# Weight preparation of two FFNs: from GpSimd to VectorE, at other places, and W1 behind a semaphore of its own

### Which function is being tuned?

```python
def _sparse_ternary_linear(x, W, b, sparsity):        # phase B, W1 and W2 192 <-> 768
    absW = jnp.abs(W)
    scale, thresh = jnp.mean(absW), jnp.quantile(absW, sparsity)
    q = jnp.sign(W) * (absW > thresh)
    return jnp.einsum('bnd,hd->bnh', x, q * scale) + b

def _quant_w(w, alpha_w):                             # phase C, w1 and w2
    return round_pass(jnp.clip(w / alpha_w[:, None], QN, QP))
def _quant_act(x, alpha_a):
    a = alpha_a.mean()
    return round_pass(jnp.clip(x / a, QN, QP))
```

### Which lines change?

In phase B the four loads of W1, already first in the list, get a semaphore of their own, and VectorE waits for these alone before it makes W1 ternary. W2 is made ternary on VectorE, behind the statistics of couple 2. In phase C's weights, the scales of w2 and w1, the means and the levels are made on VectorE in the last steps of phase B, and VectorE quantizes w1 and w2: two operations ahead of its first tile and four behind tile 2, where the means and levels were. GpSimd does none of it any more.

```diff
             def first_weights():
-                dve.wait_ge(constants, 16 * len(loads))
+                dve.wait_ge(w1_loaded, 16 * len(w1_loads))
...
-            def second_weights():          # on GpSimd, behind couple 1
-                prep_p.begin(pool)
-                pool.wait_ge(late_constants, 16 * len(late_loads))
-                pool.wait_ge(thresholds, 1)
-                prep_p.mark(nc.gpsimd.memset(w2_c[:, :, D:D + 1], 1.0))
-                prep_p.mark(ts(w2_low[:], w2[:], th[:, 5:6], None, ALU.is_lt))
-                prep_p.wait(pool)
-                prep_p.link(pool, ts(w2[:], w2[:], th[:, 3:4], None, ALU.is_gt))
-                tt(w2[:], w2[:], w2_low[:], ALU.subtract).then_inc(w2_ternary, 1)
...
-            def scale_gamma2():
+            def second_ternary():          # on VectorE
                 dve.wait_ge(late_constants, 16 * len(late_loads))
+                prep(nc.vector.memset(w2_c[:, :, D:D + 1], 1.0))
                 ts(gb2[:, 0, :], gb2[:, 0, :], scale[:, 1:2], None, ALU.mult).then_inc(thresholds, 1)
+                prep(ts(w2_low[:], w2[:], th[:, 5:6], None, ALU.is_lt))
+                stt(w2[:].rearrange("p a b -> p (a b)"), w2[:].rearrange("p a b -> p (a b)"), th[:, 3:4],
+                    w2_low[:].rearrange("p a b -> p (a b)"), ALU.is_gt, ALU.subtract).then_inc(w2_ternary, 1)
+            def invert_second():
+                nc.vector.reciprocal(W.inv_w2[:], W.alpha_w2[:]).then_inc(W.inverted, 1)
...
+            def prepare_levels():          # what prepare_ffn() did, without the mean of alpha_a1
...
+            def invert_first():
+                nc.vector.reciprocal(W.inv_w1[:], W.alpha_w1[:]).then_inc(W.inverted, 1)
...
+                if s0 and isinstance(s0[0], int) and s0[0] == 2:
+                    second_ternary()
+                if s3 and isinstance(s3[0], int) and s3[0] == COUPLES - 2:
+                    invert_second()
+                if s3 and isinstance(s3[0], int) and s3[0] == COUPLES - 1:
+                    prepare_levels()
+                if s3 and isinstance(s3[0], int) and s3[0] == COUPLES:
+                    invert_first()
...
-            def quantize(step):            # phase C, on GpSimd, six steps behind tiles 4 to 9
...
-            def invert_scales():
-                nc.vector.reciprocal(inv_w1[:], alpha_w1[:])
-                nc.vector.reciprocal(inv_w2[:], alpha_w2[:]).then_inc(inverted, 1)
...
-            def prepare_ffn():
...
+            def quantize_first():          # phase C, on VectorE
+                dve.wait_ge(W.inverted, 2)
+                prep_v.link(dve, tt(w1[:], w1[:], inv_w1[:].unsqueeze(1).broadcast_to([KP, KT, HID]), ALU.mult))
+                prep_v.link(dve, ts(w1[:], w1[:], QN, QP, ALU.max, ALU.min))
+            def quantize_second():
+                ts(q1[:], w1[:], ROUND, -ROUND, ALU.add, ALU.add).then_inc(weights_ready, 1)
+                prep_v.link(dve, tt(w2[:], w2[:], inv_w2[:].unsqueeze(1).broadcast_to([128, HJ, D]), ALU.mult))
+                prep_v.link(dve, ts(w2[:], w2[:], QN, QP, ALU.max, ALU.min))
+                ts(q2[:], w2[:], ROUND, -ROUND, ALU.add, ALU.add).then_inc(weights_ready, 1)
...
                         if isinstance(n, int) and n == 2:
-                            prepare_ffn()
+                            quantize_second()
...
+            quantize_first()
             scale_bias()
-            invert_scales()
             pipeline(dve, COUPLES, 6, body)
```

More of the change, by code:

```diff
@@ L1235, in phase_b @@
         late_constants = s("late_constants_loaded")
+        w1_loaded = s("w1_loaded")
         prep_v = Steps(s("prepare_on_vector"))
@@ L1268, in phase_b @@
         dst_t = dst.rearrange("i n d -> (i n) d").rearrange("(t c p) d -> t p c d", p=128, c=2)
-        loads = [
+        w1_loads = [
             (w1[0:KP, 0], t["f_w1"][:, 0]), (w1[KP:128, 0], t["f_w1"][0:128 - KP, 1]),
             (w1[0:KB, 1], t["f_w1"][128 - KP:KP, 1]), (w1[KB:128, 1], t["f_w1"][128 - KP:KP, 1]),
+        ]
+        loads = [
             (ident[:], t["ident"]),
@@ L1299, in body @@
                         with nc.allow_non_contiguous_dma(reason="small vectors by row"):
+                            for to, of in w1_loads:
+                                sp.dma_start(to, of).then_inc(w1_loaded, 16)
                             for to, of in loads:
@@ L1475, in body @@
                     last.then_inc(r_ready, 1)
-                    if isinstance(n, int) and n == 1:
-                        second_weights()
             pipeline(pool, COUPLES, 6, body)
@@ new lines, in _ @@
+            W, of_w = weights, weights.steps
+            def invert_second():
+                dve.wait_ge(W.loaded, 16 * len(W.loads))
+                nc.vector.reciprocal(W.inv_w2[:], W.alpha_w2[:]).then_inc(W.inverted, 1)
+                dve.wait_ge(W.inverted, 1)
+                of_w.begin(dve)
+                means = W.means
+                of_w.link(dve, nc.vector.tensor_reduce(means[:, 0:1], W.alpha_a1[:], X, ALU.add))
+                of_w.link(dve, ts(means[:, 0:1], means[:, 0:1], 1.0 / D, None, ALU.mult))
@@ new lines, in prepare_levels @@
+            def prepare_levels():
+                means, levels = W.means, W.levels
+                of_w.link(dve, nc.vector.tensor_reduce(means[:, 1:2], W.alpha_a2[:], X, ALU.add))
+                of_w.link(dve, ts(means[:, 1:2], means[:, 1:2], 1.0 / HID, None, ALU.mult))
+                of_w.link(dve, nc.vector.reciprocal(means[:, 2:4], means[:, 0:2]))
+                of_w.mark(ts(levels[:, 0:1], means[:, 1:2], QP, None, ALU.mult))
+                of_w.mark(ts(levels[:, 1:2], means[:, 1:2], QN, None, ALU.mult))
+                of_w.mark(ts(W.inv_a1[:], eps[:], 0.0, means[:, 2:3], ALU.mult, ALU.add))
+                of_w.mark(ts(W.cols[:, 0, :], W.cols[:, 0, :], means[:, 0:1], None, ALU.mult))
+                of_w.wait(dve)
+                of_w.mark(tt(levels[:, 2:3], levels[:, 0:1], levels[:, 1:2], ALU.max))
+                of_w.link(dve, ts(W.alpha_w2[:], W.alpha_w2[:], means[:, 1:2], None, ALU.mult))
+                of_w.link(dve, tt(levels[:, 1:2], levels[:, 0:1], levels[:, 1:2], ALU.min))
+                of_w.mark(ts(levels[:, 0:1], levels[:, 2:3], 10.0, None, ALU.min))
+                of_w.mark(ts(levels[:, 1:2], levels[:, 1:2], -10.0, None, ALU.max))
+                nc.vector.tensor_copy(W.ident_h[:], W.ident[:]).then_inc(W.prepped, 1)
@@ L1591, in _ @@
             normalise(1, 0)
-            scale_gamma2()
             pipeline(dve, COUPLES, 6, body)
@@ L1617, in __init__ @@
         self.b2 = sb("b2", [128, D])
+        self.inv_w1 = sb("inv_w1", [KP, HID])
+        self.inv_w2 = sb("inv_w2", [128, D])
+        self.means = sb("means", [128, 4])
+        self.levels = sb("levels", [128, 3])
+        self.inv_a1 = sb("inv_a1", [128, 2])
+        self.ident_h = sb("ident_h", [128, 128], BF16)
+        self.steps = Steps(sem("c_weights_steps_on_vector"))
+        self.inverted = sem("c_weight_scales_inverted")
+        self.prepped = sem("c_weights_prepared")
         self.loaded = sem("c_weights_loaded")
@@ L1652, in phase_c @@
                                                                     W.alpha_a2, W.cols, W.b2)
+        ident_h, inv_w1, inv_w2, means, levels, inv_a1 = W.ident_h, W.inv_w1, W.inv_w2, W.means, W.levels, W.inv_a1
         power = sb("power", [128, 2])
@@ L1674, in phase_c @@
         h_mid = sb("h_mid", [128, 2, 2, D])
-        ident_h = sb("ident_h", [128, 128], BF16)
-        inv_w1 = sb("inv_w1", [KP, HID])
-        inv_w2 = sb("inv_w2", [128, D])
         q1 = sb("q1", [KP, KT, HID], BF16)
         q2 = sb("q2", [128, HJ, D], BF16)
-        means = sb("means", [128, 4])
-        levels = sb("levels", [128, 3])
-        inv_a1 = sb("inv_a1", [128, 2])
         f_stats = sb("f_stats", [128, 2, 6])
@@ L1742, in phase_c @@
         prep_v = Steps(s("ffn_prepare_on_vector"))
-        prep_p = Steps(s("ffn_prepare_on_gpsimd"))
-        inverted = s("ffn_scales_inverted")
-        f_prepped = s("ffn_prepared_on_vector")
         weights_ready = s("ffn_weights_quantized")
@@ L2021, in body @@
                         if isinstance(n, int) and n == 1:
-                            act.wait_ge(f_prepped, 1)
+                            act.wait_ge(W.prepped, 1)
                         if not (isinstance(n, int) and n <= 2):
@@ L2047, in _ @@
             pool.wait_ge(v_preset, 2)
-            def quantize(step):
[L2051 to L2059, removed]
             def body(*d):
@@ L2109, in body @@
                         tt(h_new[:, p], o[:], f_hb[:, p], ALU.add).then_inc(hn_ready, 1)
-                    if s0 and isinstance(s0[0], int) and 4 <= s0[0] < 10:
-                        quantize(s0[0] - 4)
             pipeline(pool, COUPLES, 6, body)
@@ L2121, in scale_bias @@
                 ts(b_qk[:, 0, :], b_qk[:, 0, :], DH ** -0.5, None, ALU.mult).then_inc(prepped, 1)
-            def invert_scales():
```

(5 more changed lines are left out.)

### What did one profiled run look like?

One profiled execution on the slowest core, in us unless ns is written; L12 is line 12 of the kernel. 1 busy time (PEld: TensorE's weight loads), 2 busy tenths in 40 slices (PEclk: granted clock), 3 DMA queues, 4 the chain that ended last, 5 costly groups with the idle time before them and its releaser, 6 DMA issues. The chain is left out here.

```text
span 3184.1 us, 82752 instructions
## 1 busy us (share of the span) xinstructions
PE 2967.3 (93%) x28414; PEld 2593.5 (81%) x28414; DVE 2342.2 (74%) x6843; ACT 1426.0 (45%) x3596; POOL 1678.8 (53%) x3513
## 2 busy tenths in 40 slices
PE   3999999999999999999996999997899999999996
PEld 3788888888888888888775888886799999999995
DVE  3777888787878777676754666666688888888885
ACT  1343433334343434343333333332366666666664
POOL 3555555555555555555525666663444444544444
PEclk8899999999999999999988999998899999999997
DMA  3111111111111111111004111111011111111110
GB/s 96 29 40 37 33 43 33 43 33 43 30 45 30 36 41 33 43 33 43 23 8 104 60 59 59 59 59 36 18 33 34 32 30 33 31 32 31 33 32 21
DMA packets 254846, 126.75 MB, mean 40 GB/s; under 512 B 139604, under 2 KB 253012, under 8 KB 254676
## 3 DMA queue, kind: packets, MB, share of 16 engines
q1 hardware_dynamic: 254772, 125.80, 15.2%
HBM read 90.26 MB, written 29.04 MB: 37 GB/s over the span
## 5 line engine op out<-in xcount | busy, mean ns | idle before, releaser
L485 PE MATMUL bank<-a_xf_t,a_w_gu 96*128 96x256 f32 x1568 | 378.4, 385 | 7.2 <-ACT a_xf_t L773 0.7
L485 PEld LDWEIGHTS bank<-a_xf_t,a_w_gu 96*128 96x128 f32 x1568 | 284.2, 191 | 51.2 <-DVE a_gated L968 18.6
L1409 ACT ACTIVATE b_gelu<-bank,b_b,b_scale 128x256 f32<-128x256 f32 x294 | 139.4, 569 | 292.0 <-PE bank L1349 292.0
L539 PE MATMUL bank<-a_w_tok,a_pixels 128*128 128x192 f32 x1176 | 206.4, 333 | 34.7 <-DVE keep L954 33.6
L1374 PE MATMUL bank<-b_w_centred,b_gelu 128*128 128x193 f32 x1176 | 207.6, 332 | 28.0 <-DVE b_h_new L1572 15.1
L539 PEld LDWEIGHTS bank<-a_w_tok,a_pixels 128*128 128x128 f32 x1176 | 195.2, 194 | 39.9 <-DVE keep L954 33.6
L1374 PEld LDWEIGHTS bank<-b_w_centred,b_gelu 128*128 128x128 f32 x1176 | 193.9, 191 | 38.6 <-ACT b_gelu L1409 20.1
L1044 DVE TENSOR_TENSOR a_scores<-bank,a_mask 128x384 f32<-128x384 f32 x392 | 191.2, 549 | 42.4 <-PE bank L497 41.9
L497 PEld LDWEIGHTS bank<-a_qk_t 16*128 16x128 f32 x2352 | 173.1, 190 | 44.4 <-DVE a_scores L1044 25.6
L699 ACT ACTIVATE a_qk_sq<-bank 128x384 f32<-128x384 f32 x98 | 48.2, 492 | 346.0 <-PE bank L504 346.0
L497 PE MATMUL bank<-a_qk_t 16*128 16x128 f32 x2352 | 191.8, 292 | 1.5 <-ACT a_xf_t L773 1.5
(11 more groups left out here) (323 smaller groups left out, 8104.1 us busy)
## 6 DMA issues: line engine op xcount, KB each, us to landing
residual<-a_h_new SPq DMA_DIRECT2D x49, 192.0 KB, 2.1
b_h_in<-residual SPq DMA_DIRECT2D x49, 192.0 KB, 2.4
b_h_res<-residual SPq DMA_DIRECT2D x49, 192.0 KB, 2.5
residual<-b_h_new SPq DMA_DIRECT2D x49, 192.0 KB, 2.0
c_h_in<-residual SPq DMA_DIRECT2D x196, 48.0 KB, 2.0
c_h_res<-residual SPq DMA_DIRECT2D x196, 48.0 KB, 2.0
out<-c_h_new SPq DMA_DIRECT2D x196, 48.0 KB, 1.9
a_pixels<-pixels SPq DMA_DIRECT2D x14, 588.0 KB, 4.5
```

The source lines that it names most:

```text
L485: last = pe.matmul(gu_p[j % 2][:, part * N2:(part + 1) * N2], w_gu[:, k, part, j * 128:(j + 1) * 128], xf_t[:, k, :], start=(k == 0), stop ...
L539: last = pe.matmul(tok_p[:, c, :], pixels[:, p, k, c * FC:(c + 1) * FC], w_tok[:, k, :], start=(k == 0), stop=(k == PIX_T - 1))
L1409: nc.scalar.activation(gelu[:, p, j, :], up_p[j], ACT.Gelu_apprx_tanh, bias=b1[:, j:j + 1], scale=scale[:, 0:1]).then_inc(gelu_ready, 1)
```

### How fast was the old version?

| | |
|---|---|
| median of 3 runs | 3177.51 us (3177.5 to 3180.48) |
| the profiled execution: time, span | 3185.89 us, 3184.1 us |
| busy share of the span: PE, DVE, POOL, ACT | 93%, 74%, 53%, 45% |
| phase B, first LayerNorm row to last store issued | 1682.11 to 2197.02 us |
| 1680 to 1720 us: PE busy, granted clock | 19.72 of 40 us, 0.70 |
| 1800 to 2150 us (phase B, steady): PE, DVE busy | 331.55, 235.49 of 350 us |
| 2200 to 2250 us (head of phase C): PE, DVE busy, granted clock | 33.52, 36.31 of 50 us, 0.74 |
| 2250 to 2310 us: the same | 53.03, 40.68 of 60 us, 0.82 |
| 2310 to 2400 us (phase C, steady): the same | 90.00, 74.12 of 90 us, 1.00 |
| `c_y` at line 2188, first tiles (2209.78, 2211.59 us) | 0.38 us each |
| 12 matmuls of line 1830: starting at 2235.65, at 2249.43 us | 1.50 us, 2.77 us |
| 128x1536 f32 on VectorE: two inputs (L1564), one input (L1529) | 1.75 us, 1.02 us |

### Did it help?

New time over old: 0.9887, so faster.

The changed kernel takes 3142.48 us, median of 5 runs (3139.95 to 3149.71); the kernel before, timed beside it on the same chip, 3180.05 us. The ratio is 0.9887, 95% interval 0.9874 to 0.9901: about 36 us faster (37.6 by the two medians), with 29 forecast. The profiled execution of the changed kernel took 3142.48 us and has a span of 3140.7 us, 43.4 us less than the profiled one of before.

What follows compares the result with a forecast made beforehand. TensorE was taken to bound both phases in their steady stretches. The terms -7 -5 -12.6 -6 +1.5 gave about -29 us, hence 3149 us, 8 times in 10 between 3138 and 3160.

Steps and rivals of the forecast that it cites:

- W2 on VectorE: Head of phase B: transposes and W2 matmuls start about 7 us earlier, W1's 3 us lying inside these.
- The reciprocals leave the head of phase C: Path to phase C's first tile: reciprocals of 4.94 and 1.29 us go, two w1 passes come; about 5 us gained.
- TensorE's 12.6 us of waits for the normalised rows: Early phase C: of TensorE's 28.3 us waiting for `c_y`, all but the first tile's 15.7 go, 12.6 us.
- The clock behind those waits: Phase C: after each stall twelve matmuls took 2.77 us, usually 1.50, by the lower clock; 5 to 8 us gained.
- 1.5 us lost at the end of phase B: Phase B's last steps: VectorE gains about 11 us of work, the largest piece nearly filling idle time; 1 to 2 us lost.
- The feared other side: Phase B's added 11 us lie wholly on the path, phase C's stalls become VectorE waits: about 3188 us; slower, chance 0.02.

### Why was the prediction right in its steps and short by the clock?

The main cause of the gain is shown: GpSimd no longer quantizes w1 and w2 beside the first tiles of phase C. With those six pieces put back alone, the stretch from phase C's first transpose to the first down-projection of its second FFN took 92.7 us, as before (92.8), against 66.3 in the changed kernel, and the kernel 3172.8 us against 3142.5.

The forecast was 3149 us, a gain of about 29; measured were 3142.5 against 3180.05 us. Its terms, one by one:

- *W2 on VectorE, about 7 us, with W1's 3 us inside it.* Right: the head of phase B fell from 38.9 to 30.8 us. With W2 alone back on GpSimd it took 37.8, so W2's place is worth 7.0. With W1 alone waiting for all constants again, W1 started 2.5 us later and the head took 31.1, where three executions with W1's semaphore took 30.2 to 30.8: the start of W1 is worth 0.3 to 0.9, since VectorE waits for couple 2's rows behind it anyway. Of the 8.1 us by which the head fell, 1.4 are TensorE's busy time for the same 84 matmuls (18.1 to 16.7 us), a term that the sum did not have.
- *The reciprocals leave the head of phase C, about 5 us.* Right: first load to first transpose 10.2 before, 5.0 after. VectorE's two passes over w1 fit into the time until the rows are there; without them it was 4.9.
- *TensorE's 12.6 us of waits for the normalised rows go.* Right: in the stretch TensorE's idle time fell from 13.1 to 0.9 us. A normalisation of 0.38 us lasted 4.88 beside a GpSimd piece of 5.37 and ended 0.1 us after it, though its scale was there 1.2 us before it started. The Trainium skill's page "SBUF — State Buffer", section "Who interferes with whom", says that VectorE in a mode that uses both of its port pairs, and GpSimd, exclude each other for a whole instruction, and names `tensor_scalar` among the operations that can enter such a mode. The trace agrees: 4.88 against 0.38 us beside a piece, and the usual 0.87 us beside a piece for an operation that reads a PSUM bank.
- *The clock behind those waits, 5 to 8 us, put down as 6.* This is the step that failed, and only in size: it was 14.3 us, TensorE's busy time in the stretch being 79.7 us before and 65.4 after for the same 986 matmuls, at a granted clock of 0.81 and 0.96. I had read one group, twelve matmuls of 2.77 us instead of 1.50, as what a wait leaves behind. In the profile before, the lower level lasts much longer. Its timeline at three of TensorE's waits, and behind the one of 2.79 us at 2273.86:

```profile
2229.74 0.42 PE L1892 MATMUL bank<-c_ident,c_y 128*96 128x128 f32 x2 [1.94 <-DVE c_y L2188]
...
2242.66 0.42 PE L1892 MATMUL bank<-c_ident,c_y 128*96 128x128 f32 x2 [3.51 <-DVE c_y L2188]
...
2273.86 0.42 PE L1892 MATMUL bank<-c_ident,c_y 128*96 128x128 f32 x2 [2.79 <-DVE c_y L2188]
...
2275.82 2.24 PE L1822 MATMUL bank<-c_w_v,c_y_t 96*64 96x96 f32 x16
...
2283.08 1.75 PE L1859 MATMUL bank<-c_k_t,c_q_t 32*64 32x64 f32 x48
...
2285.21 2.77 PE L1830 MATMUL bank<-c_y_t,c_w_q 96*128 96x128 f32 x12
...
2288.62 1.50 PE L1830 MATMUL bank<-c_y_t,c_w_k 96*128 96x128 f32 x12
```

  From 2274.5 to about 2288 us the groups run at little more than half speed (1.75 where 1.10 is usual, 2.77 where 1.50 is): nearly 14 us at the lower of the clock's two levels, 1.2 GHz instead of 2.4, behind a wait of 2.79. Behind the wait of 1.94 it lasted about 3.5 us, behind that of 3.51 about 10 (granted clock 0.50 from 2230.3 to 2233.3 and from 2243.8 to 2253.8). Half of these 27 us is 13.6, nearly the whole of the 14.3; the clock's start at phase C's first transpose, 6 us before and 5 after, makes only about 0.5. That this does not need GpSimd's traffic was shown by waits of the same size made on VectorE alone: busy time 79.0 us, clock 0.82, with GpSimd as idle there as in the changed kernel.
- *1.5 us lost at the end of phase B.* Too much: the last seven couples' stretch there grew by 0.8 us (65.3 to 66.1), and phase B behind its head by 0.1 in all.

Together -8.1, -5.2, -12.2, -14.3 and +0.1 make -39.7 us in the two profiled executions; the timed runs give about -36 to -38. Against the forecast's sum that is 10.6 us more, 8.3 of them the clock. The rest of the 43.4 us between the two spans lies ahead of phase B, where nothing was changed.

The feared other side, that all of the 11 us added at phase B's end lie on the path and that waits on VectorE's own passes replace those on GpSimd's, did not come: the first cost the 0.8 us above, and the six passes took about 6.5 us on VectorE (1.75, 0.95, 0.95, 1.35, 0.76, 0.76), where GpSimd's took 25, and stood at places where VectorE had time.

### What carries over to other kernels?

An operation of VectorE that takes ten times its usual time is itself the symptom: look for what GpSimd runs beside it, and count the stretch, not the engine's load. Waits of 2 to 4 us on TensorE cost as much again afterwards, by the clock: here 12.2 us of waits brought 14.3 us of slower matmuls, unevenly, since 1.94 us of waiting left about 3.5 us at the lower level and 2.79 us nearly 14. To price such a wait, compare the busy time of the whole stretch with the same matmuls in a steady one. And a wait that stands first in a chain is worth only what the next wait behind it leaves: W1 came 2.5 us earlier, and the head ended at most 0.9 us earlier.

### What did the runs show of the hardware that was not expected?

- The hold works in the other direction too. In the changed kernel, at the head of phase B, GpSimd's normalised rows `b_y`, started 0.01 us behind a VectorE pass over W1, took 3.52 us where it takes 1.57 to 1.59; its two-column `b_r` took 0.86 instead of 0.20 and ended 0.05 us after VectorE's two-input pass over W2. With W1 waiting for all constants again, `b_y` took 1.58 and VectorE's wait of 0.70 us for it was gone, which offset part of W1's delay.
- The start of TensorE's clock can differ where the code is the same: behind phase C's first transpose it rose after about 5 to 6.5 us in five of the six profiled executions, and after about 24 in the one with W2 on GpSimd, worth 8.1 us in that stretch with next to no wait in it (0.5 us). There is one trace of each kernel, so what made it late stays open. Differences of a few us between whole runs say little here; the same stretch in two traces says more, if the granted clock is read beside it.
